# A recommendation tower: one planned order of pieces in place of four bursts per tile

**Profile.** One profiled execution on the slowest core, in us unless ns is written; L12 is line 12 of the kernel. 1 busy time (PEld: TensorE's weight loads), 2 busy tenths in 40 slices (PEclk: granted clock), 3 DMA queues, 4 the chain that ended last, 5 costly groups with the idle time before them and its releaser, 6 DMA issues.

```text
span 415.2 us, 13820 instructions
## 1 busy us (share of the span) xinstructions
PE 362.5 (87%) x6165; PEld 327.9 (79%) x6165; DVE 215.1 (52%) x306; ACT 180.8 (44%) x498; POOL 273.7 (66%) x296
## 2 busy tenths in 40 slices
PE   0958879859999599999999899999999979689796
PEld 0857768748999589998999789988998868577676
DVE  3799646854555353567455655574457630211220
ACT  3595525351355413555355525462446243713332
POOL 4777777777777777777777777777777777710000
PEclk9999989998999869999999999999999998959889
DMA  7996744432333423333333433333232222200000
GB/s 200 253 250 198 125 80 115 95 95 55 84 82 85 79 63 77 79 90 83 81 84 86 78 86 83 85 78 91 77 85 63 58 53 53 57 22 2 2 0 2
DMA packets 24080, 35.43 MB, mean 85 GB/s; under 512 B 6927, under 2 KB 17807, under 8 KB 24022
## 3 DMA queue, kind: packets, MB, share of 16 engines
q0 software_dynamic: 9216, 18.89, 17.7%
q1 hardware_dynamic: 14344, 14.12, 15.6%
q10 hardware_dynamic: 462, 1.54, 1.4%
HBM read 34.52 MB, written 0.01 MB: 83 GB/s over the span
## 4 chain that ended last, share of the span: by engine, by line
POOL 48%; PE 20%; issue 18%; DMA 6%; DVE 4%; ACT 3%; SPq 1%; DVEq 0%
POOL rows_in L409 48%; PE mlp_ps L515 3%; DMA vecs<-tbl 3%; DMA rows_in<-tbl,ids_sb 3%; PE mlp_ps L526 3%; PE pick_ps L448 3%; PE turn_ps L431 2%; PE pick_ps L450 2%; PE gram_ps L467 2%; PE mlp_ps L496 2%; DVE tab_lo L586 2%; DVE hots L598 2%; ACT pairs_row L569 2%; PE mlp_ps L511 1%; PE mlp_ps L484 1%
## 5 line engine op out<-in xcount | busy, mean ns | idle before, releaser
L409 POOL DMA_INDIRECT rows_in<-tbl,ids_sb x288 | 272.8, 947 | 91.5 <-issue 86.3
L598 DVE TENSOR_TENSOR hots<-id_rows,row_of 125x1024 fp32r<-125x1024 int32 (+1 forms) x136 | 159.5, 1188 | 118.6 <-PE pick_ps L450 117.2
L448 PE MATMUL pick_ps<-hots,tab_hi 125*128 125x256 f32 x528 | 158.7, 328 | 16.3 <-DVE hots L598 15.9
L450 PE MATMUL pick_ps<-hots,tab_lo 125*128 125x256 f32 x528 | 140.6, 293 | 0.0
L448 PEld LDWEIGHTS pick_ps<-hots,tab_hi 125*128 125x128 f32 x528 | 106.0, 201 | 20.0 <-issue 16.7
L450 PEld LDWEIGHTS pick_ps<-hots,tab_lo 125*128 125x128 f32 x528 | 106.6, 202 | 0.9
L709 ACT COPY vecs<-turn_ps 128x128 f32<-128x128 f32 (+3 forms) x128 | 60.2, 536 | 52.0 <-PE turn_ps L431 51.3
L431 PE MATMUL turn_ps<-ident,rows_in 128*128 128x128 f32 x304 | 51.9, 293 | 24.2 <-DMA rows_in<-tbl,ids_sb 22.4
L467 PE MATMUL gram_ps<-vecs 128*26 128x26 f32 x4096 | 53.7, 193 | 4.6 <-issue 3.0
L467 PEld LDWEIGHTS gram_ps<-vecs 128*26 128x26 f32 x4096 | 44.7, 105 | 15.9 <-issue 6.1
L431 PEld LDWEIGHTS turn_ps<-ident,rows_in 128*128 128x128 f32 x304 | 33.7, 145 | 28.4 <-DMA rows_in<-tbl,ids_sb 24.1
(11 more groups left out here) (35 smaller groups left out, 166.5 us busy)
## 6 DMA issues: line engine op xcount, KB each, us to landing
id_rows<-id_columns SPq DMA_DIRECT2D x32, 256.0 KB, 5.0
rows_in<-tbl,ids_sb POOLq DMA_INDIRECT x288
rows_in<-dense SPq DMA_DIRECT2D x16, 64.0 KB
vecs<-tbl SPq DMA_DIRECT2D x2, 448.0 KB
w_pairs<-W_top SPq DMA_DIRECT2D x3, 234.0 KB
w_pairs<-tbl SPq DMA_DIRECT2D x1, 560.0 KB
w_sb<-W_top SPq DMA_DIRECT2D x1, 512.0 KB
hidden<-tbl ACTq DMA_DIRECT2D x1, 448.0 KB
```

The lines of the kernel that those rows point to most:

```text
L409: nc.gpsimd.indirect_dma_start(rows_in[:, k % E_RING, i, :], None, tables[f], bass.IndirectOffsetOnAxis(ap=ids_sb[:, t * F + f:t * F + f + ...
L448: nc.tensor.matmul(out, tab_hi[0:KR, chunk_at[i] + c, :], hots[0:KR, a % HOT_RING, k, :], start=(c == 0), stop=False)
L450: mm = nc.tensor.matmul(out, tab_lo[0:KR, chunk_at[i] + c, :], hots[0:KR, a % HOT_RING, k, :], start=False, stop=(c == chunks[i] - 1))
L598: nc.vector.tensor_tensor(hots[0:KR, a % HOT_RING, 0:w, :], id_rows[0:KR, u % ID_RING, at:at + WIDE].unsqueeze(1).to_broadcast([KR, w, WIDE]),
```

**Old kernel.**

| what | value |
|---|---|
| median of three runs | 418.48 us |
| the profiled execution's own time | 417.2 us |
| its span | 415.2 us |
| TensorE matmuls busy | 362.5 us (87%) |
| GpSimd busy | 273.7 us (66%) |
| VectorE busy | 215.1 us (52%) |
| ScalarE busy | 180.8 us (44%) |
| mean granted TensorE clock | 0.954 |

**Computes.**

```python
e = jnp.stack([tbl_0[ids[:, 0]], ..., tbl_25[ids[:, 25]]], axis=1)     # 2048 x 26 x 128
sd = jnp.einsum('bfd,bd->bf', e, dense)
ss = jnp.einsum('bfd,bgd->bfg', e, e)
pairs = ss[:, iu, ju]                                                  # upper triangle, 325
z = jnp.concatenate([dense, sd, pairs], axis=1)
h = jnp.concatenate([z, dense], axis=1)                                # 2048 x 607
h = jnp.maximum(h @ W_top1 + b_top1, 0.0)                              # 512
h = jnp.maximum(h @ W_top2 + b_top2, 0.0)                              # 256
y = h @ W_top3                                                         # 1
```

**Patch.** A function `planned()` runs when the kernel is built. It keeps one clock per engine, advances them with a duration for each kind of piece, and at each step appends the piece that is ready at TensorE's clock with the best priority (turn, products, rows and pairs, layers, picks), or the one that is ready first. Picks go ahead of all others while they are behind a schedule that follows the amount of other work done. A pick is now a whole group of up to four steps. Turns may run up to two tiles ahead of their products. The places of the copies of picks, of the table splits, and of the loads of ids and dense rows follow from the same order. The eight one-hot tables are as before.

```diff
+HOT_STEP = 0.295
+LATE = 0.4
+REST, AHEAD = 195.0, 10.0
+TABLE_AT = (6.0, 3.1)
...
-    BURSTS = 4
-    AHEAD = 1
-    def steps_after(t, i):
-        n, k = divmod(t * BURSTS + i + 1 + AHEAD, BLOCK * BURSTS)
-        here, then = steps_to[units_to[min(n + 1, BLOCKS)]], steps_to[units_to[min(n + 2, BLOCKS)]]
-        return here + (then - here) * k // (BLOCK * BURSTS)
...
-    TURN_AFTER = [0, 1, 1, 2, 3, 3]
...
+    def planned():
+        order, put = [], {}
+        pe, act, dve, pool = 8.0, 8.0, 3.0, 3.5
...
+        while prods or layers or picks or rows:
+            k = len(landed)
+            while k < len(turns) and (k < E_RING or k - E_RING < len(turned)):
+                t, g = turns[k]
+                pool = max(pool, turned[k - E_RING] if k >= E_RING else 0.0) + 1.247 * len([x for x in members[t][g] if x])
+                landed.append(pool + 2.2)
+                k += 1
...
+            if len(turned) < len(landed):
+                t, g = turns[len(turned)]
+                old = group_of[t] - 3
+                if (t < X_SLOTS or ("products", t - X_SLOTS, QUARTERS - 1) in put) and \
+                        (g or old < 0 or ("layer1", old, M1 - 1) in put):
+                    ready.append((max(landed[len(turned)] + LATE, turn_free), 0, ("turn", t, g)))
...
+            if picks:
+                a = picks[0]
...
+                    at = max(hot_at[a], lo_at[i] if first_use[i] == a else 0.0)
+                    if a == hots_to[u]:
+                        at = max(at, pick_free[u % 2])
+                    n, part = divmod(BLOCKS * (rest + AHEAD) / REST, 1)
...
+                    due = a < here + (then - here) * part
...
+                    ready.append((at, 4 if was_pick or not due else -1, ("pick", 0, a)))
+            now = [x for x in ready if x[0] <= pe + 0.05]
+            at, _, piece = min(now, key=lambda x: x[1]) if now else min(ready, key=lambda x: x[0])
...
+            if name == "turn":
+                turns_n = len(members[x][y])
+                pe += 0.107 * turns_n + 0.05
+                turned.append(pe)
...
+            elif name == "products":
+                pe += 0.78
...
+            elif name == "pick":
+                u, half, i, c, w = hot_groups[y]
+                pe += 0.242 * w
...
+    order, put, _, _, _ = planned()
...
             pe.wait_ge(ident_ready, 1)
-            do_share(at_first())
-            pe.wait_ge(gram_zero, 2)
-            for t in range(TILES):
-                do_share(before[t])
-                for i in range(BURSTS):
-                    products(t, i)
-                    do_share(between(t, i))
-            do_share(before[TILES])
+            do_share(order)
```

More of the change, by code:

```diff
@@ L116, in dlrm_kernel @@
     group_at = [sum(len(m) for m in members[:t]) for t in range(TILES)]
+    group_of_turn = [(t, g) for t in range(TILES) for g in range(len(members[t]))]
     ring_rows = [0] * E_RING
@@ L151, in dlrm_kernel @@
-    TURN_AFTER = [0, 1, 1, 2, 3, 3]
+    QUARTERS = 4
     ROWS_FILL = 8
     FILLS = [range(r, min(r + ROWS_FILL, C)) for r in range(0, C, ROWS_FILL)]
-    rows_of = lambda g: [("rows", g, r) for r in FILLS]
     rows_on_dve = lambda fill: (FILLS.index(fill) - len(FILLS)) % 2 == 1
[L156 to L178, removed]
-            else:
-                late[part[0]].append(part)
@@ L181, in dlrm_kernel @@
[L181 to L204, removed]
@@ L207, in dlrm_kernel @@
-    use_at = {}
[L208 to L211, removed]
+    row_pieces = [[("rows", g, r) for r in FILLS] + [("pairs", g, c) for c in range(CH)] for g in range(len(GROUPS))]
+    layer_pieces = [[("layer1", g, m) for m in range(M1)] + [("layer2", g, m) for m in range(M2)] + [("layer3", g, 0)]
+                    for g in range(len(GROUPS))]
@@ new lines, in planned, with append, shown, low @@
+    def planned():
+        order, put = [], {}
+        pe, act, dve, pool = 8.0, 8.0, 3.0, 3.5
+        bank_free, banks = [0.0, 0.0], 0
+        rest = 0.0
+        turn_free, gram_free, pick_free = 0.0, [0.0, 0.0], [0.0, 0.0]
+        landed, turned, hot_at, done = [], [], {}, {}
+        turns = [(t, g) for t in range(TILES) for g in range(len(members[t]))]
+        prods = [(t, i) for t in range(TILES) for i in range(QUARTERS)]
+        rows, layers = [x for g in row_pieces for x in g], [x for g in layer_pieces for x in g]
+        picks = list(range(HOTS))
+        to_place = [(t, x) for t in range(TILES)
+                    for x in ([range(0, units_to[t // BLOCK + 1] - units_to[t // BLOCK])] if t % BLOCK else
+                              [range(0, units_to[t // BLOCK + 1] - units_to[t // BLOCK] - 1),
+                               range(units_to[t // BLOCK + 1] - units_to[t // BLOCK] - 1,
+                                     units_to[t // BLOCK + 1] - units_to[t // BLOCK])])]
+        if True:
+            to_place = [(0, range(x, x + 1)) for x in range(units_to[1])] + [x for x in to_place if x[0] > 0]
+        def append(piece, at):
+            order.append(piece)
+            put[piece] = at
+        def shown(i):
+            return TABLE_AT[0] + TABLE_AT[1] * i
+        def low(i, dve, act):
+            for _ in range(lows_to[i + 1] - lows_to[i]):
+                dve = max(dve, act) + 0.65
+            return dve
+        def high(i, act):
+            return max(act, shown(i)) + 1.04 + 0.3 * (lows_to[i + 1] - lows_to[i])
+        lo_at = {}
+        for i in range(2):
+            act = high(i, act)
+            if i == 0:
+                dve = low(0, dve, act)
+                for a in range(HOT_RING):
+                    dve += hot_groups[a][4] * HOT_STEP + 0.05
+                    hot_at[a] = dve
+            else:
+                dve = low(1, dve, act)
+            lo_at[i] = dve
+        w1_waits = True
+        while prods or layers or picks or rows:
[5 more added lines that the diff above has]
+                k += 1
+            while to_place:
+                t, x = to_place[0]
+                u = units_to[t // BLOCK] + x[-1]
+                if ("took", u) not in done or t >= X_SLOTS and ("products", t - X_SLOTS, QUARTERS - 1) not in put:
+                    break
+                append(("place", t, x), act)
+                act = max(act, done["took", u], done[("products", t - X_SLOTS)] if t >= X_SLOTS else 0.0) + 0.25 + 0.3 * len(x)
+                done["placed", t] = act
+                to_place.pop(0)
+            ready = []
+            if len(turned) < len(landed):
[4 more added lines that the diff above has]
+                    ready.append((max(landed[len(turned)] + LATE, turn_free), 0, ("turn", t, g)))
+            if prods:
+                t, i = prods[0]
+                last = group_at[t] + len(members[t]) - 1
+                g = group_of[t]
+                if len(turned) > last and not any(x[0] == t for x in to_place) and \
+                        (i != 1 or t != g_first[g] or g == 0 or row_pieces[g - 1][len(FILLS) - 1] in put):
+                    ready.append((max(done["turn", last], done["placed", t], gram_free[i // 2] if i % 2 == 0 else 0.0), 1,
+                                  ("products", t, i)))
+            if rows:
+                piece = rows[0]
+                g, n = piece[1], row_pieces[piece[1]].index(piece)
+                free = bank_free[banks % 2]
+                if ("table", NH - 1, 0) in put and ("products", g_last[g], QUARTERS - 1) in put and (
+                        n != len(FILLS) or g == 0 or ("layer1", g - 1, M1 - 1) in put):
+                    if n == 0:
+                        free = max(free, done["taken", g_last[g]])
+                    if n == len(FILLS):
+                        free = max(free, done["rows", g])
+                    ready.append((free, 2, piece))
+            if layers:
+                piece = layers[0]
+                g = piece[1]
+                free = bank_free[banks % 2]
+                if row_pieces[g][-1] in put:
+                    need = {"layer1": ("pairs", g), "layer2": ("layer1", g), "layer3": ("layer2", g)}[piece[0]]
+                    ready.append((max(free, done[need]), 3, piece))
+            if picks:
+                a = picks[0]
+                u, half, i, c, w = hot_groups[a]
+                n = units[u][0]
+                ends = a + 1 == hots_to[u + 1]
+                if (not ends or n < 2 or all(x[0] >= BLOCK * (n - 1) for x in to_place)) and i in lo_at:
+                    at = max(hot_at[a], lo_at[i] if first_use[i] == a else 0.0)
+                    if a == hots_to[u]:
+                        at = max(at, pick_free[u % 2])
+                    n, part = divmod(BLOCKS * (rest + AHEAD) / REST, 1)
+                    n = min(int(n), BLOCKS)
+                    here, then = (hots_to[units_to[min(x, BLOCKS)]] for x in (n + 1, n + 2))
+                    due = a < here + (then - here) * part
+                    was_pick = bool(order) and [x for x in order if x[0] not in ("place", "table")][-1:] and \
```

(155 more changed lines are left out.)

**Estimate beforehand.** GpSimd and TensorE together were taken to bound the kernel. Last transposes at 367.5, about 4 us copy and products, 20 chain, 2 store: floor 394; plus 8 backlog, 402 in the profile, near 404 us timed (range 394 to 413).

**Outcome.** The kernel now needs 7.1% more time.

The changed kernel takes 448.79 us (median of four runs, 443.87 to 452.25) against 418.12 us: the ratio is 1.0707, with a 95% interval from 1.0587 to 1.0827. It is slower by 7%, where 404 us was forecast.

What follows compares the result with a forecast made beforehand.

Steps and rivals of the forecast that it cites:

- The change removes no work. It lets one-hot picks fill gaps and run ahead: TensorE's order: same work, moved into about 31 us of idle time before 366 us, shrinking the 41 us behind it.
- The strongest rival: Build-time order: wrong duration estimates make TensorE wait; 1 us more per tile leaves 418 us; within 2% had chance 0.19.
- The last rows still land near 367 us: GpSimd's 288 gathers: number and queue unchanged, so the last gathered rows arrive near 367 us as before.
- The chain from the last quarter of products to the store: Kernel's end, last products to store: 23.6 us before with tile 14's layers mixed in, 19 to 20 us alone.
- the backlog: TensorE work left behind 366 us because not all early gaps can be filled: about 8 us expected to survive.
- tile 15's own 15 us of work: TensorE after 366 us: of 41 us of work there, only the last tile's estimated 15 us has to stay.
- TensorE was said to start near 13 us: TensorE's start in the kernel before: near 13 us, leaving about 31 us idle before 366 us.

**Why the prediction was wrong.**

- **The main cause.** The changed kernel is slower because its planner puts up to four quarters of a tile's pair products (64 matmuls and 64 weight loads each in the profile) back to back. Such a run is up to 512 matmuls and weight loads, of which 256 last 1.3 to 1.9 us, while TensorE's instructions arrived in packets of 256 that were never less than 3.3 us apart. A run that reaches a packet's end before the next packet has landed stops there, and one that holds two ends mostly does: TensorE stood 25.4 us in front of product matmuls with nothing else to wait for, against 3.0 us before. With the planner's order held to 2.0 us between quarters the waits were 3.1 us and the kernel took 409.7 us in place of 448.8; with the quarters joined again in that same order it took 440.8 us. In the kernel before, the same joining cost nothing (418.1 us), and with half a packet of harmless instructions put ahead of it it cost 26 us (444.2 us, 27.2 us of such waits). All 47 stops of over 0.5 us inside products, in nine traces, lie at one and the same place of the 256 instructions of a packet, and end 1.2 to 1.6 us after a packet has landed. That the kernel before hardly stopped when joined was the luck of where its packets end.
- **The step that failed** is "The change removes no work. It lets one-hot picks fill gaps and run ahead". The forecast priced a piece by its busy time wherever it stands. But a quarter of products in a row with others costs more than one between picks or layers: the longer work between them had been the time in which instructions came in. The strongest rival was said to be wrong durations in the plan; with every duration 7% longer the repaired order took 409.5 us in place of 409.7, so that was not it either.
- **A second price came on top.** Keeping the quarters apart gave back 39 us, but only 22.3 us of waits. Another 11.7 us is the busy time of the same 6165 matmuls, 370.2 against 358.5 us, at a mean granted clock of 0.919 against 0.958; behind 366 us the changed kernel ran at 0.66 to 0.74, the kernel before at 0.84. Of TensorE's two levels, 2.4 and 1.2 GHz, it was on the lower one for 71.6 us in the changed kernel, for 34.2 us with the quarters apart and for 38 us in the kernel before. All four of the changed kernel's stretches at the lower clock before 340 us began inside a stop of the products or within 2 us of its end. That the waits bring the lower clock fits these rows, and no run tried it by itself.
- **"The last rows still land near 367 us" was wrong too,** as a result of the same cause: TensorE was late to free the buffers for gathered rows, GpSimd waited 15.2 us for it (1.2 us before), and the last gather started at 377.2 us. With the quarters apart it started at 364.6 us.
- **What was right.** With the waits nearly gone, filling gaps is worth something: 409.7 us against 417.5 for the kernel before in the same trial, with 328.5 us of TensorE's work done by 366 us in place of 321.5. The 409.7 us are 6 us above the 404 us forecast for the changed kernel. The chain from the last quarter of products to the store had been put at 19 to 20 us alone. With the quarters apart it took 19.1 us from the last two quarters, which stand together there (385.87 to 404.94), so about 18.4 us from the last one, an estimate that takes off half of the pair's 1.27 us; the term was near. The term that was too small is the backlog, put at 8 us beyond tile 15's own 15 us of work: after 366 us there TensorE was still busy 30.0 us (18.66 + 11.30) where 23 were expected. A slip without weight: TensorE was said to start near 13 us in the kernel before, and its first matmul is at 10.4, so it was idle 34 us from there to 366 us, not 31.
- **How the losses add up.** TensorE's busy time grew by 7.7 us (362.5 to 370.2). Its idle time grew by 18.9 us (415.2 - 362.5 = 52.7 before, 441.8 - 370.2 = 71.6 after): 22.4 us more of waits for instructions, and 3.5 us less of all others. That is the whole 26.6 us between the spans.

**What to carry to other kernels.**

A scheduler for an unrolled kernel needs the instruction count of a piece as well as its duration: dense runs of tiny matmuls (here 5 to 7 ns per instruction) should be cut to less than one packet of instructions and laid between long ones. That isn't a full guard: quarters of half a packet still stopped twice each in the kernel before (0.7 and 2.3 us) and in the one with the quarters apart (1.5 us, and 1.3 us just behind two that stood together). An "issue" wait in the middle of a run of equal matmuls whose inputs are there, and which comes back about once per tile, is the sign to look for; a shift of the whole stream by half a packet, with idle instructions at the start, tests it in one run. A version that measures well may only be lucky in where its packets end, as the joined kernel was, so such runs are better cut even if they cost nothing today.

**What the runs showed of the hardware that had not been expected.**

- TensorE's instruction packets (16 KB, 256 instructions) came in no quicker than one per 3.3 us in any run, and 4.0 us apart in the last stretch of the changed kernel where the DMA engines did nothing else. The Trainium skill, Runtime: NRT & Kernel Launch, section "Instruction fetch mechanics", explains the hiding by a floor on how fast instructions are issued; product matmuls and weight loads went at 5 to 7 ns each (128 of each in 1.27 to 1.86 us), and the fetch was not hidden.
- The waits in mid-kernel, beside the gathers, were longer (up to 3.9 us in the changed kernel, 4.3 us in the shifted one) than in the quiet end (1.9 and 2.4 us). In the two longest the packet itself took 0.97 and 0.93 us, no more than in the short ones; it was its start that came late, 3.8 and 4.2 us after the packet end before was passed, against 0.8 us in the two stops of the quiet end. Whether the DMA traffic delays the start was not tried.
- 32 small matmuls at the start, in time that was idle, moved the joined kernel's time by 26 us; 64 moved it by under 1 us, and brought a 50th packet (12,788 instructions in the trace, and 50 packets of 256 hold 12,800). The 32 were not tried on the kernel before with its quarters single.
- An fp32 matmul of 26 columns shows as two matmuls and two weight loads, an fp32 transpose as one.
